# Second-layer attentions reordered: all tanh sums on GpSimd, softmax kept in PSUM, the maximum subtracted in sixteen 128-wide exponentials

## The chip, the core and the metric

One core of a Trainium2 chip runs the whole program. The metric is the device time of one execution in microseconds. Before the change the median of three runs is 3646.58 us (3645.49 to 3646.68).

## What is computed

A decoder of two layers on x (64 sequences of 128 positions by 128 features) with a context of 77 positions per sequence: self-attention, cross-attention, butterfly feed-forward; then, in the second layer, causal self-attention with 16 heads of 64, a cross-attention of an additive kind, and a feed-forward of eight experts, of which each position uses two. After every sublayer the residual is added and each row is normalised. All data are fp32. The change concerns the second layer's two attentions alone. For one sequence they compute:

```python
# self-attention (16 heads, causal)
s = softmax(mask(x @ Wq[h] @ (x @ Wk[h]).T / 8))     # 128 x 128 per head
x = layernorm(x + concat_h(s @ (x @ Wv[h])) @ Wo)
# additive cross-attention over the 77 context positions
feat = x @ W                                         # 128 x 128
rho[f, t] = sum_d w[d] * tanh(feat[f, d] + txt[t, d]) + row_0[t]
a = softmax_t(rho)
acc_k[f] = sum_t a[f, t] * row_k[t]                  # k = 1, 2
g_k = tanh(acc_k + b_k)
x = layernorm(x + (x * g_1 + g_2))
```

`txt`, `row_0`, `row_1` and `row_2` come from the context and are laid down earlier in the program.

## The kernel before

The five stages follow each other, with a barrier between. x stays in SBUF as `x_all` (128 positions by 64 sequences by 128). The fourth stage, `attentions_1` (L1167), handles one sequence per round. It is a software pipeline: `rounds` (L43) calls `body(i, u, on)` for rounds i = 0, 1, ..., and `on(k)` is true where sequence i - k exists. `PEEL_1` = 12 rounds are written out, the others run as a loop of four, and a few rounds drain. Each engine has its own body with its own program order; semaphores tie them. Every body runs over four slots c = 0 to 3, and chunk c of the self-attention is four heads (512 columns).

Self-attention, in the terms of the code: `xs` is loaded by SP from `x_all`, turned by TensorE into bank `pM` (`pX`) and copied to `xT` (L1516). TensorE multiplies `xT` with `wa` (the product of Wq and Wk of a head) into the bank `pP` (L1342), DVE copies it to `tT` (L1580). The same single bank `pP` also takes the two halves of the values (L1347), which ScalarE copies to `v` (L1504). So queries and values follow each other through one bank, and `values` waits for `s_tT`. `scores` (L1353, L1355) adds the mask and the scores into `pS0` or `pS1`. DVE takes the negated maximum `nm` (L1601). ScalarE makes four exponentials of 128 columns from PSUM into `p` in SBUF, each with its row sum to `den` (L1474). DVE inverts `den` (L1594), GpSimd multiplies `p` with it into `pn` (L1694), TensorE turns `pn` (L1365), DVE (even chunks, L1608) and ScalarE (odd, L1511) copy `pT`, TensorE mixes the values into `pY` (L1377), ScalarE copies `yT` (L1498), TensorE projects with `wo` (L1435) into `pM`, DVE adds the residual (L1614), takes the statistics (L105, L115); GpSimd makes the inverse root (L134, L138), DVE applies the norm straight into `x_all` (L145).

Cross-attention, `BEHIND` = 4 rounds and more behind: SP loads `rows` from `x_all` when the norm is done (L1303); TensorE turns and projects it in a bank `pN` of its own (L1449, L1423), ScalarE copies `t_xT` and `feat` (L1522, L1542). The tanh of 77 x 128 columns is cut into chunks of 16 context positions, `CH`: four of 2048 columns, one of 1664. The sums `feat + txt` are made by DVE for chunks 0 and 3 (L1567) and by GpSimd for 1, 2, 4 (`ON_POOL`, L1681) into four buffers `args`; ScalarE takes tanh into three buffers `th` (L1483); TensorE reduces over d with the column `w` into `pR` (L1392). DVE copies `rho_s` (L1587), TensorE turns it (L1416), DVE adds `row_0` and takes the maximum (L1657, L1660), ScalarE the exponential with its sum (L1533), DVE the two weighted sums (L1643), ScalarE the gates (L1550), DVE the gating (L1627), residual (L1631), statistics and norm (L145). At the end of SP's program `load_ahead` (L57) loads the experts' weights for the next stage, behind SP's last round.

## Time and profile before

| what | value |
|---|---|
| median of three runs | 3646.58 us |
| profiled execution | 3650.66 us, span of its trace 3648.9 us |
| TensorE matmul, busy | 3130.1 us, 86% of the span |
| VectorE (DVE) | 2814.2 us, 77% |
| ScalarE (ACT) | 2163.2 us, 59% |
| GpSimd (POOL) | 2042.0 us, 56% |
| granted TensorE clock, mean | 0.938 |
| copy of x transposed, second layer (one per sequence) | first at 1377.5 us, last at 2942.1 us |

PE is TensorE's matmuls, PEld its weight loads. The share of an engine is an average over five stages with different limits, so the stage of the change has to be read by itself. A "round" below is the distance from one sequence's instruction to the same instruction for the next sequence. Instructions overlap a little: the next one of an engine may start before the record of the last one ends, so what an instruction takes out of its engine's time is read from start to start.

### The profile page before, as it was taken

What the parts mean: (1) busy time and instruction counts of PE and PEld (TensorE: products, weight loads), DVE (VectorE), ACT (ScalarE), POOL (GpSimd) and SP (SyncE); (2) the same over time, 40 slices, a digit from 0 to 9 for tenths busy, and PEclk for the clock granted to TensorE, in tenths of its full rate; (3) what the DMA queues carried; (4) which work ended last, traced back from release to release, by engine and by line L of the source; (5) the groups of instructions that cost most, each with busy time, mean ns of one, the idle gap of its engine ahead of it and who ended that gap; (6) DMA issues with size and microseconds to landing.
All of it is one profiled execution on the core that took longest, in us unless ns stands there. A gap on an engine that the chain in (4) does not pass through costs nothing. (4 is left out here: it accounts for less than half of the span.)

```text
span 3648.9 us, 75780 instructions
## 1 busy us (share of the span) xinstructions
PE 3130.1 (86%) x21777; PEld 2121.6 (58%) x21777; DVE 2814.2 (77%) x5119; ACT 2163.2 (59%) x6152; POOL 2042.0 (56%) x1982
## 2 busy tenths in 40 slices
PE   6999999999786499999998989899999886399993
PEld 3555555555563368666666666666666653377772
DVE  5888888888677654899999999999999996234444
ACT  4666666666574235877777777777777774033331
POOL 4667667666335212865656565666665664375335
PEclk9999999999898799999999999999999995599996
DMA  1100000002114110000000000000000002033332
GB/s 48 47 4 4 5 4 5 4 5 80 66 39 147 62 45 10 14 11 14 11 12 10 13 10 13 10 13 10 13 10 13 10 11 54 23 108 95 84 86 70
DMA packets 167618, 118.08 MB, mean 32 GB/s; under 512 B 49483, under 2 KB 152459, under 8 KB 167179
## 3 DMA queue, kind: packets, MB, share of 16 engines
q1 hardware_dynamic: 149248, 92.70, 9.5%
q0 software_dynamic: 8192, 16.79, 1.5%
q10 hardware_dynamic: 9995, 6.54, 0.6%
q8 instruction: 66, 1.08, 0.1%
q14 instruction: 117, 0.96, 0.1%
HBM read 58.87 MB, written 36.14 MB: 26 GB/s over the span
## 5 line engine op out<-in xcount | busy, mean ns | idle before, releaser
L1483 ACT ACTIVATE t_th<-t_args 128x2048 f32<-128x2048 f32 (+1 forms) x320 | 593.2, 1856 | 303.6 <-DVE t_args L1567 289.3
L1681 POOL TENSOR_TENSOR t_args<-t_feat,t_txt 128x2048 f32<-128x2048 f32 (+1 forms) x192 | 659.9, 3438 | 15.0 <-ACT t_th L1483 15.0
L1567 DVE TENSOR_TENSOR t_args<-t_feat,t_txt 128x2048 f32<-128x2048 f32 x128 | 647.4, 5058 | 4.3 <-issue 1.1
L1694 POOL TENSOR_TENSOR s_pn<-s_p,s_rden 128x512 f32<-128x512 f32 x256 | 268.2, 1048 | 644.5 <-DVE s_rden L1594 644.5
L478 ACT ACTIVATE a_pe<-a_pS,a_nmx 128x128 f32<-128x128 f32 x1024 | 290.8, 366 | 284.5 <-DVE a_nmx L416 284.2
L1474 ACT ACTIVATE s_p<-s_pS,s_nm 128x128 f32<-128x128 f32 x1024 | 364.4, 380 | 28.4 <-DVE s_nm L1601 28.4
L1392 PE MATMUL t_pR<-t_th,t_wz 128*32 128x512 f32 (+1 forms) x2560 | 350.4, 623 | 30.4 <-ACT t_th L1483 29.0
L566 POOL TENSOR_TENSOR a_kr<-a_kT,a_hmask 64x1024 f32<-64x1024 f32 x128 | 277.8, 2170 | 123.0 <-ACT a_kT L506 118.0
L1342 PEld LDWEIGHTS s_pP_<-s_xT,s_wa 128*128 128x128 f32 x2048 | 256.6, 196 | 112.2 <-issue 108.6
L301 PE MATMUL a_pS<-a_kr,a_ql 128*128 128x512 f32 x512 | 272.1, 613 | 34.2 <-ACT a_pe L478 27.9
L1342 PE MATMUL s_pP_<-s_xT,s_wa 128*128 128x128 f32 x2048 | 285.5, 283 | 1.5 <-ACT s_v L1504 1.1
L1355 PEld LDWEIGHTS s_pS<-s_xT,s_tT 128*128 128x128 f32 x2048 | 268.9, 191 | 9.6
L1355 PE MATMUL s_pS<-s_xT,s_tT 128*128 128x128 f32 x2048 | 269.9, 275 | 0.0
L1347 PE MATMUL s_pP_<-s_wv,s_xT 128*128 128x512 f32 x256 | 149.4, 667 | 137.8 <-DVE s_tT L1580 137.8
L411 DVE COPY_PREDICATED a_pS<-a_beside,a_bs 128x512 f32<-128x512 uint32 x256 | 244.0, 953 | 24.6 <-issue 3.0
L305 PE MATMUL a_pU<-a_kr,a_qu 128*128 128x512 f32 x512 | 262.6, 594 | 0.0
L1580 DVE COPY s_tT<-s_pP_ 128x512 f32<-128x512 f32 x256 | 174.8, 683 | 67.7 <-PE s_pP_ L1342 65.2
L1474 ACT ACTIVATION_READ_ACCUMULATOR s_p<-s_pS,s_nm 128x1 f32 x1024 | 223.8, 219 | 0.0
L2080 DVE TENSOR_TENSOR e_h<-e_sg,e_pU 128x344 f32<-128x344 f32 x160 | 81.8, 511 | 166.3 <-PE e_pU L1911 159.8
L406 DVE COPY_PREDICATED a_pS<-a_above,a_pU 128x512 f32<-128x512 uint32 x256 | 177.5, 693 | 34.0 <-PE a_pU L305 32.3
L1961 ACT ACTIVATE e_sg<-e_pG 128x344 f32<-128x344 f32 x160 | 73.2, 457 | 218.7 <-PE e_pG L1907 218.6
L416 DVE TENSOR_REDUCE a_nmx<-a_pS 128x4 f32<-128x512 f32 x256 | 177.0, 692 | 23.5
(281 smaller groups left out, 7269.9 us busy)
## 6 DMA issues: line engine op xcount, KB each, us to landing
e_rows_in<-a_blank SPq DMA_DIRECT2D x20, 512.0 KB, 5.3
e_xb<-e_rows_in SPq DMA_DIRECT2D x40, 256.0 KB
e_rows_out<-e_yb SPq DMA_DIRECT2D x40, 256.0 KB, 2.4
t_terms<-t_row_all SPq DMA_DIRECT2D x64, 115.5 KB, 3.8
b_wu<-in_L_ffn_up_weights SPq DMA_DIRECT2D x9, 512.0 KB, 4.4
b_wd<-in_L_ffn_down_weights SPq DMA_DIRECT2D x9, 512.0 KB, 6.0
a_xs<-x_all SPq DMA_DIRECT2D x64, 64.0 KB, 1.8
c_xs<-x_all SPq DMA_DIRECT2D x64, 64.0 KB
```

The costliest lines, as they stand in the source:

```text
L301: nc.tensor.matmul(pS[c % 2][:], ql[par][:, g, :], kr[par][:, c * 512:(c + 1) * 512], start=True, stop=True)
L305: nc.tensor.matmul(pU[:], qu[par][:, g, :], kr[par][:, c * 512:(c + 1) * 512], start=True, stop=True).then_inc(s_su, 1)
L478: last = nc.scalar.activation(pe_[c][:, j * S:(j + 1) * S], pS[c % 2][:, j * S:(j + 1) * S], ACT.Exp, bias=nmx[c][:, j:j + 1])
L566: nc.gpsimd.tensor_tensor(heads(kr[par][r, g * 1024:(g + 1) * 1024], 8), spread(kT[par][r, :], 8, 1), spread(hmask[r, :], S, 2), ALU.mult) ...
L1342: last = nc.tensor.matmul(pP[:, j * S:(j + 1) * S], wa[:, HQ * c + j, :], xT[q][:], start=True, stop=True)
L1355: last = nc.tensor.matmul(pS[c % 2][:, j * S:(j + 1) * S], tT[c % 2][:, j * S:(j + 1) * S], xT[par][:], start=False, stop=True, skip_group ...
L1392: last = nc.tensor.matmul(pR[32 * j:32 * j + 32, 0:w * S], wz[:, 31 - r:63 - r], th[TH[k]][:, b0:b0 + w, :].rearrange("p t f -> p (t f)"), ...
L1474: last = nc.scalar.activation(p[c][:, j * S:(j + 1) * S], pS[c % 2][:, j * S:(j + 1) * S], ACT.Exp, bias=nm[c % 2][:, j:j + 1], accum_out= ...
L1483: nc.scalar.activation(th[TH[k]][:, 0:nt, :], args[BUFFER[k][0]][:, 0:nt, :], ACT.Tanh).then_inc(c_th, 1)
L1567: nc.vector.tensor_tensor(args[BUFFER[k][0]][:, 0:nt, :], spread(feat[par][:], nt, 1), spread(txt[ring][:, t0:t0 + nt], S, 2), ALU.add).th ...
L1681: nc.gpsimd.tensor_tensor(args[BUFFER[k][0]][:, 0:nt, :], spread(feat[par][:], nt, 1), spread(txt[ring][:, t0:t0 + nt], S, 2), ALU.add).th ...
L1694: nc.gpsimd.tensor_tensor(heads(pn[cc % 2][:], HQ), heads(p[cc][:], HQ), spread(rden[cc][:], S, 2), ALU.mult).then_inc(s_pn, 1)
```

## The change

The function `attentions_1` is rewritten; the arithmetic of the layer stays. Part by part:

- All five sums `feat + txt` are on GpSimd, each chunk in a buffer `args[k]` of its own. Tanh is taken in place, so the `th` buffers go. GpSimd's waits are on the reduction of the same chunk one sequence before.
- The softmax stays in PSUM: ScalarE's four exponentials per chunk (with the maximum as bias) write back to the bank `pS` that they read and no longer sum; DVE sums the keys of the four heads (`s_den`), inverts, and multiplies out of PSUM into `pn`. A pair of banks `pS` is now held until `pn` is made (`scores` waits for `s_pn`, no longer for `s_ex`).
- Values and the last query chunk have a bank of their own (`pP[1]`), queries 0 to 2 have `pP[0]`. The bank `pN` is given up: the turned rows and `pF` lie in `pM` with `pX`, `pO` and `pC`, and `middle_free` makes each of the five uses wait for the reader of the one before.
- ScalarE makes all four copies `pT` and the gating (Identity with scale and bias). GpSimd makes the second residual, the product of `ex` with the two rows (DVE sums it), and applies both norms in two steps. The first norm's result goes to `rows`, from which TensorE reads, and SP stores it into `x_all`; the load of `rows` goes. The second's goes to `xo` and SP stores that.
- Lags: the sums are 6 rounds behind as before, but chunks 3 and 4 are taken by ScalarE in the next round, and all but chunk 0 are reduced in the next round. Places in each engine's order move accordingly.
- SP waits for both last stores (`c_out`) before `load_ahead`.

The diff, cut to this:

```diff
-        pX, pO, pC = pM[:, 0:S], pM[:, 128:128 + D], pM[:, 256:256 + T2P]
-        pT_, pY, pP = (bank(f"s_p{k}_") for k in "TYP")
+        pX, pO, pC, pF = pM[:, 0:S], pM[:, 128:128 + D], pM[:, 256:256 + T2P], pM[:, 336:336 + S]
+        pT_, pY = bank("s_pT_"), bank("s_pY_")
+        pP = [bank(f"s_pP{k}") for k in range(2)]
...
+        READERS = ((c_rho, LAG_RHO), (s_xT, 0), (c_xT, LAG_ROWS), (s_y, LAG_Y), (c_feat, LAG_ROWS))
...
+        def middle_free(eng, i, use):
+
+            for k in range(1, len(READERS) + 1):
+                done, lag = READERS[use - k]
+                t = i - lag - (1 if use - k < 0 else 0)
+                if not isinstance(t, int) or 0 <= t < n:
+                    eng.wait_ge(done, t + 1)
+                    return
...
+                if on(LAG_ROWS):
...
+                    if awaited(t - 3):
+                        sp.wait_ge(c_mul, t - 3)
...
+                if on(LAG_NORM):
                     sp.wait_ge(norm["normed"], t + 1)
-                    sp.dma_start(rows[par][:], x_all[:, bass.ds(t, 1), :].rearrange("s b d -> s (b d)")).then_inc(c_x[par], 16)
+                    sp.dma_start(x_all[:, bass.ds(t, 1), :].rearrange("s b d -> s (b d)"), rows[par][:]).then_inc(c_kept[par], 16)
+                if on(LAG_Z):
...
+                    sp.wait_ge(norm_c["normed"], t + 1)
+                    sp.dma_start(x_all[:, bass.ds(t, 1), :].rearrange("s b d -> s (b d)"), xo[q][:]).then_inc(c_out[q], 16)
+            rounds(sp, n, LAG_Z, body, PEEL_1)
+            for k in range(2):
+                sp.wait_ge(c_out[k], 16 * (n // 2))
             load_ahead(sp, s_ahead, ahead)
...
             def turn_queries(a, q, c):
                 if c == 0:
                     pe.wait_ge(s_xT, a + 1)
-
-                if c in (0, 3):
-                    if awaited(4 * a + c):
-                        pe.wait_ge(s_tT, 4 * a + c)
+                    if awaited(4 * a - 1):
+                        pe.wait_ge(s_tT, 4 * a - 1)
+                elif c == 3:
+                    pe.wait_ge(s_v, 2 * a + 2)
                 else:
-                    if awaited(2 * a + c):
...
+                    pe.wait_ge(s_tT, 4 * a + c)
...
+                    last = nc.tensor.matmul(pP[c // 3][:, j * S:(j + 1) * S], wa[:, HQ * c + j, :], xT[q][:], start=True, stop=True)
                 last.then_inc(s_tq, 1)
...
             def values(a, q, k):
-                pe.wait_ge(s_tT, 4 * a + k + 1)
...
+                if k == 0:
+                    if awaited(4 * a):
+                        pe.wait_ge(s_tT, 4 * a)
+                else:
+                    pe.wait_ge(s_v, 2 * a + 1)
+                nc.tensor.matmul(pP[1][:], xT[q][:], wv[:, k * 512:(k + 1) * 512], start=True, stop=True).then_inc(s_vp, 1)
...
             def scores(x, par, c):
                 pe.wait_ge(s_tT, 4 * x + c + 1)
                 if awaited(4 * x + c - 1):
-                    pe.wait_ge(s_ex, 4 * x + c - 1)
+                    pe.wait_ge(s_pn, 4 * x + c - 1)
...
             def turn_probs(x, c):
                 pe.wait_ge(s_pn, 4 * x + c + 1)
...
                 for c in range(4):
                     if on(1):
                         turn_queries(i - 1, q, c)
+                    if c == 0 and on(LAG_RHO):
...
+                        pe.wait_ge(c_rs, t + 1)
+                        middle_free(pe, i, 0)
...
                     lag, cc = back(c, 1)
                     if on(lag):
                         scores(i - lag, (par + lag) % 2, cc)
-                    if c == 2 and on(BEHIND + 3):
...
+                    if c == 2 and on(LAG_ROWS):
...
+                        pe.wait_ge(norm["normed"], t + 1)
+                        middle_free(pe, i, 2)
+                        nc.tensor.transpose(pX, rows[q][:], ident[:]).then_inc(c_xp, 1)
...
                     if on(1) and c < 2:
                         values(i - 1, q, c)
+                    if c == 0 and on(LAG_RED):
+                        reduce(i - LAG_RED, 1)
+                        reduce(i - LAG_RED, 2)
                     lag, cc = back(c, 3)
                     if on(lag):
                         turn_probs(i - lag, cc)
...
+                    if c == 1 and on(0):
...
+                        middle_free(pe, i, 1)
+                        nc.tensor.transpose(pX, xs[par][:], ident[:]).then_inc(s_xp, 1)
+                    if c == 2 and on(LAG_Y):
...
                         pe.wait_ge(s_yT, 2 * t + 2)
+                        middle_free(pe, i, 3)
...
                     if on(2):
                         mix(i - 2, par, c)
...
+                    if c == 3 and on(LAG_ROWS):
...
+                        pe.wait_ge(c_xT, t + 1)
+                        middle_free(pe, i, 4)
+                        nc.tensor.matmul(pF, wf[:], rowsT[q][:], start=True, stop=True).then_inc(c_fg, 1)
+                    if c == 1 and on(LAG_RED):
+                        reduce(i - LAG_RED, 3)
+                    if c == 2 and on(LAG_RED):
+                        reduce(i - LAG_RED, 4)
+                    if c == 3 and on(LAG_SUMS):
+                        reduce(i - LAG_SUMS, 0)
+            rounds(pe, n, LAG_RHO, body, PEEL_1)
...
             def exps(x, c):
                 act.wait_ge(s_nm, 4 * x + c + 1)
                 for j in range(HQ):
-                    last = nc.scalar.activation(p[c][:, j * S:(j + 1) * S], pS[c % 2][:, j * S:(j + 1) * S], ACT.Exp,
-                                                bias=nm[c % 2][:, j:j + 1], accum_out=den[c][:, j:j + 1])
+                    head = pS[c % 2][:, j * S:(j + 1) * S]
+                    last = nc.scalar.activation(head, head, ACT.Exp, bias=nm[c % 2][:, j:j + 1])
                 last.then_inc(s_ex, 1)
...
+            def tanh(t, k):
+                act.wait_ge(c_sum, NCH * t + k + 1)
+                nc.scalar.activation(args[k][:], args[k][:], ACT.Tanh).then_inc(c_th, 1)
...
+                    if c == 0 and on(3):
+                        mixed_out(i - 3, q, 1)
+                    if c == 2 and on(2):
+                        mixed_out(i - 2, par, 0)
+                    if c == 0 and on(LAG_Z):
...
+                        act.wait_ge(c_acc, t + 1)
+                        act.wait_ge(c_rd, t + 1)
...
+                    if c == 0 and on(LAG_RED):
+                        tanh(i - LAG_RED, 3)
+                    if c == 1 and on(LAG_RED):
+                        tanh(i - LAG_RED, 4)
+                    if c == 2 and on(LAG_SUMS):
+                        tanh(i - LAG_SUMS, 0)
+                    if c == 3 and on(LAG_SUMS):
+                        tanh(i - LAG_SUMS, 1)
+                    if c == 2 and on(LAG_ROWS):
+                        t = i - LAG_ROWS
+                        act.wait_ge(c_xp, t + 1)
...
+                        nc.scalar.copy(rowsT[q][:], pX).then_inc(c_xT, 1)
                     if on(1) and c < 2:
                         a = i - 1
...
+                        nc.scalar.copy(v[q][:, c * 512:(c + 1) * 512], pP[1][:]).then_inc(s_v, 1)
+                    lag, cc = back(c, 1)
+                    if on(lag):
+                        exps(i - lag, cc)
+                    if c == 1 and on(LAG_RHO):
...
+                        nc.scalar.activation(ex[par][:], rho[par][:, 0:T2], ACT.Exp, bias=nmx[par][:],
+                                             accum_out=dens[par][:]).then_inc(c_ex, 1)
+                    if c == 1 and on(LAG_Z):
+                        t = i - LAG_Z
+                        act.wait_ge(c_g, t + 1)
+                        act.wait_ge(c_kept[q], landed(t, q))
+                        if awaited(t - 1):
+                            act.wait_ge(c_z2, t - 1)
+                        nc.scalar.activation(z[q][:], x_all[:, bass.ds(t, 1), :].rearrange("s b d -> s (b d)"), ACT.Identity,
+                                             bias=g[q][:, 1:2], scale=g[q][:, 0:1]).then_inc(c_z, 1)
...
+                        nc.scalar.copy(feat[q][:], pF).then_inc(c_feat, 1)
+                    if c == 3 and on(LAG_SUMS):
+                        tanh(i - LAG_SUMS, 2)
...
+            def below_max(x, c):
+                dve.wait_ge(s_s, 4 * x + c + 1)
+                if awaited(4 * x + c - 1):
+                    dve.wait_ge(s_ex, 4 * x + c - 1)
+                nc.vector.tensor_reduce(nm[c % 2][:], heads(pS[c % 2][:], HQ), AX, ALU.max, negate=True).then_inc(s_nm, 1)
+
+            def normalise(x, c):
+                s3 = heads(pS[c % 2][:], HQ)
+                dve.wait_ge(s_ex, 4 * x + c + 1)
+                nc.vector.tensor_reduce(den[c % 2][:], s3, AX, ALU.add).then_inc(s_den, 1)
+                dve.wait_ge(s_den, 4 * x + c + 1)
+                nc.vector.reciprocal(rden[c % 2][:], den[c % 2][:]).then_inc(s_rd, 1)
+                dve.wait_ge(s_rd, 4 * x + c + 1)
+                if awaited(4 * x + c - 1):
+                    dve.wait_ge(s_tp, 4 * x + c - 1)
+                nc.vector.tensor_tensor(heads(pn[c % 2][:], HQ), s3, spread(rden[c % 2][:], S, 2), ALU.mult).then_inc(s_pn, 1)
 
...
+                        below_max(i - lag, cc)
...
+                    lag, cc = back(c, 2)
+                    if on(lag):
+                        normalise(i - lag, cc)
...
+                    if c == 3 and on(LAG_RHO):
+                        t = i - LAG_RHO
+                        dve.wait_ge(c_mul, t + 1)
...
+                        nc.vector.tensor_reduce(acc[par][:], scr[par][:], AX, ALU.add).then_inc(c_acc, 1)
+                    if c == 2 and on(LAG_Z):
+                        t = i - LAG_Z
+                        dve.wait_ge(c_z2, t + 1)
+                        norm_measure(nc, dve, norm_c, t, q, z2[q][:])
...
+                if k == 0:
+                    pool.wait_ge(c_feat, t + 1)
+                    terms_loaded(pool, t, ring)
+                if awaited(NCH * (t - 1) + k + 1):
+                    pool.wait_ge(c_red, NCH * (t - 1) + k + 1)
+                nc.gpsimd.tensor_tensor(args[k][:], spread(feat[par][:], nt, 1),
+                                        spread(txt[ring][:, t0:t0 + nt], S, 2), ALU.add).then_inc(c_sum, 1)
...
+            def norm_put(parts, centred, t, par, out, y):
...
+                nc.gpsimd.tensor_tensor(centred[par][:], y, parts["mv"][par][:, 0, 0:1].broadcast_to([S, D]),
+                                        ALU.subtract).then_inc(parts["centred"], 1)
...
+                nc.gpsimd.tensor_tensor(out[par][:], centred[par][:], parts["rstd"][par][:, 0:1].broadcast_to([S, D]),
+                                        ALU.mult).then_inc(parts["normed"], 1)
...
+                if on(LAG_NORM):
+                    norm_put(norm, yc, t, par, rows, y[par][:, 0, :])
+                if on(LAG_SUMS):
+                    sums(i - LAG_SUMS, par, (u + 2) % 4, 0)
+                    sums(i - LAG_SUMS, par, (u + 2) % 4, 1)
+                if on(LAG_Z):
...
+                    pool.wait_ge(c_z, t + 1)
...
+                    nc.gpsimd.tensor_tensor(z2[q][:, 0, :], z[q][:], x_all[:, bass.ds(t, 1), :].rearrange("s b d -> s (b d)"),
+                                            ALU.add).then_inc(c_z2, 1)
+                if on(LAG_RHO):
...
+                    pool.wait_ge(c_ex, t + 1)
...
+                    nc.gpsimd.tensor_tensor(scr[par][:], spread(ex[par][:], 2, 1), terms[u][:, 1:3, 0:T2], ALU.mult).then_inc(c_mul, 1)
+                if on(LAG_SUMS):
+                    sums(i - LAG_SUMS, par, (u + 2) % 4, 2)
+                    sums(i - LAG_SUMS, par, (u + 2) % 4, 3)
+                if on(LAG_Z):
...
+                    norm_put(norm_c, zc, t, q, xo, z2[q][:, 0, :])
+                if on(LAG_SUMS):
+                    sums(i - LAG_SUMS, par, (u + 2) % 4, 4)
```

## Rows read from the trace of the kernel before

**Rows 1.** Stretch, busy PE, PEld, DVE, ACT, POOL (instructions), granted clock, DMA share, GB/s.

```profile
100.00:900.00 800.00, 757.52 (x4852) 434.58 (x4851) 694.76 (x1358) 516.09 (x1697) 546.10 (x679) 1.00 0.03 10
...
1612.80:2942.10 1329.30, 1202.13 (x9591) 842.51 (x9590) 1234.31 (x1683) 969.34 (x2552) 804.57 (x561) 0.97 0.06 12
```

**Rows 2.** Copies of x transposed: ns min/median/max, first and last start.

```profile
L1516 ACT COPY s_xT<-s_pM x7: 267/273/326, 1377.5 to 1465.5; 128x128 f32<-128x128 f32 x7
...
L1516 ACT COPY s_xT<-s_pM x52: 267/269/273, 1612.8 to 2942.1; 128x128 f32<-128x128 f32 x52
```

**Rows 3.** Waits from 1612.8 to 2942.1 us: total us, times, longest.

```profile
ACT t_th L1483 <- DVE t_args L1567: 244.7, 102, 3.7
...
PE s_pP_ L1347 <- DVE s_tT L1580: 125.0, 79, 2.2
```

**Rows 4.** Timeline of DVE: start us, duration us, instruction.

```profile
2402.03 5.07 DVE L1567 TENSOR_TENSOR t_args<-t_feat,t_txt 128x2048 f32<-128x2048 f32 x1
...
2407.70 0.65 DVE L1601 TENSOR_REDUCE s_nm<-s_pS 128x4 f32<-128x512 f32 x1
...
2422.05 3.58 DVE L1643 CUSTOM_DVE_ANT_0 t_scr<-t_ex,t_terms 128x77 f32<-128x77 f32 x1
```

**Rows 5.** Timeline of POOL, the same stretch.

```profile
2407.86 1.04 POOL L1694 TENSOR_TENSOR s_pn<-s_p,s_rden 128x512 f32<-128x512 f32 x1 [2.91 <-DVE s_rden L1594]
...
2412.04 0.22 POOL L134 TENSOR_SCALAR s_vare<-s_mv 128x1 f32<-128x1 f32 x1
...
2412.88 3.61 POOL L1681 TENSOR_TENSOR t_args<-t_feat,t_txt 128x2048 f32<-128x2048 f32 x1
...
2421.85 3.68 POOL L1681 TENSOR_TENSOR t_args<-t_feat,t_txt 128x2048 f32<-128x2048 f32 x1
```

**Rows 6.** Timeline of PE, same stretch; in brackets idle time and releaser.

```profile
2409.28 1.05 PE L1355 MATMUL s_pS<-s_xT,s_tT 128*128 128x128 f32 x8
...
2410.93 1.12 PE L1347 MATMUL s_pP_<-s_wv,s_xT 128*128 128x512 f32 x2 [0.60 <-DVE s_tT L1580]
...
2411.89 0.60 PE L1365 MATMUL s_pT_<-ident,s_pn 128*128 128x128 f32 x4
...
2419.30 1.13 PE L1347 MATMUL s_pP_<-s_wv,s_xT 128*128 128x512 f32 x2 [1.92 <-DVE s_tT L1580]
```

**Rows 7.** Timeline of ACT, the same stretch.

```profile
2407.21 1.91 ACT L1483 ACTIVATE t_th<-t_args 128x2048 f32<-128x2048 f32 x1 [1.62 <-DVE t_args L1567]
...
2409.03 0.35 ACT L1474 ACTIVATE s_p<-s_pS,s_nm 128x128 f32<-128x128 f32 x1
...
2410.39 1.60 ACT L1483 ACTIVATE t_th<-t_args 128x1664 f32<-128x1664 f32 x1
...
2411.88 0.59 ACT L1498 COPY s_yT<-s_pY_ 128x512 f32<-128x512 f32 x1
...
2412.34 0.61 ACT L1504 COPY s_v<-s_pP_ 128x512 f32<-128x512 f32 x1
```

**Rows 8.** Timeline of ACT in the first stage: exponentials without accumulators.

```profile
501.27 1.11 ACT L478 ACTIVATE a_pe<-a_pS,a_nmx 128x128 f32<-128x128 f32 x4
...
502.27 0.58 ACT L486 COPY a_pT<-a_pT_ 128x512 f32<-128x512 f32 x1
```

**Rows 9.** Single lines: duration min/median/max ns, first and last start, shapes.

```profile
L428 DVE TENSOR_TENSOR a_att<-a_pO,a_rden x64: 291/292/293, 61.0 to 948.6; 128x128 f32<-128x128 f32 x64
...
L411 DVE COPY_PREDICATED a_pS<-a_beside,a_bs x256: 699/701/2439, 35.4 to 940.6; 128x512 f32<-128x512 uint32 x128
...
L1681 POOL TENSOR_TENSOR t_args<-t_feat,t_txt x192: 2963/3607/5018, 1463.5 to 3066.5; 128x2048 f32<-128x2048 f32 x128, 128x1664 f32<-128x1664 f32 x64
```

**Rows 10.** First load of experts' weights; a stretch of busy times; last norm.

```profile
3031.24 0.48 SPq L60 DMA_DIRECT2D e_wr<-in_L_ffn_Ws  x1
...
3043.00:3044.00 1.00, 1.00 (x5) 0.37 (x2) 0.30 (x1) 0.78 (x1) 1.00 (x1) 0.63 0.48 165
...
3084.58 0.34 DVE L145 TENSOR_SCALAR x_all<-t_z,t_mv,t_rstd 128x128 f32<-128x128 f32 x1 [1.06 <-POOL t_rstd L138]
```

367 lines of the change are left out of this document (111 added, 256 removed).

## The prediction, made before the changed kernel ran

> **What bounds the kernel now.** The change touches one of five stages, the second layer's attentions, so I looked for what one of its 64 sequences costs. Listing the copies of x transposed, one per sequence, gives the period: 52 of them start between 1612.8 and 2942.1 us, so 51 rounds take 26.07 us each [rows 2]. The busy times of that stretch come next: PE 1202, DVE 1234, ACT 969, POOL 805 of 1329 us [rows 1]. DVE and PE are both above 90%; which of them bounds the other is in the waits. TensorE waits 125 us for s_tT, DVE's copy of the turned queries; ScalarE waits 245 us for DVE's sums [rows 3]. Both wait for DVE, and DVE's timeline shows why: each round holds two sums of 2048 elements, 5.07 us long, and a product of only 77 elements takes 3.58 us [rows 4]. It starts at 2422.05 and ends at 2425.6; GpSimd's sum runs from 2421.85 to 2425.5 [rows 5]. In one round the copy of tT stands behind such instructions and TensorE stops for 0.60 and 1.92 us before the values [rows 6]. So the bound is DVE's queue, a good part of it spent being held off by GpSimd, and TensorE stands close behind it.
>
> **TensorE's floor.** Its instructions stay the same in number and shape. It is busy 1202.1/51 = 23.6 us per round at a granted clock of 0.97 [rows 1]; at full clock that is 22.9. The recorded ends overlap what could follow: the scores take 1.05 us by their record but 0.89 from start to next start, and this tail is in the busy time ahead of each stop. Taken by hand over one round at full clock, 25.65 us less four stops (0.76, 2.08, and 0.4 in small ones, tails included) is 22.4. I take 22.4, with 22.9 as the other end. Of the clock: it stands at 1.00 through 800 us of the first stage, where PE is busy 95% [rows 1], and is 0.97 here, where PE stops for 1.9 us in each round. Shorter stops should bring it near 1.00.
>
> **What DVE loses and gets.** Out: two sums (10.1 us), the two held products with ex (up to 3.6), both norm outputs, half of the pT copies. In: a sum over keys and a product with 1/den for each of four chunks, both 512 wide and read from PSUM. A 512-wide PSUM instruction lasts 0.65 us and the next starts 0.6 after it [rows 4]; there are 17 of them now (4 tT, 4 maxima, 4 sums, 4 products, rho), 10.2 us, and small ones for about 2.8: 13 us of a round. Not the bound.
>
> **Can GpSimd hold the new products off?** They read scores from PSUM and 1/den from SBUF, under a GpSimd that is in a sum three quarters of the time. The first stage has the same form, its attention output out of PSUM times its own 1/den out of SBUF (L428): 64 of them, none over 293 ns, in a stage where GpSimd works 546 of 800 us [rows 1, 9]. Its predicated copy with two SBUF operands (L411) was held there, up to 2439 ns where 701 is the median [rows 9]. I take no hold. If they were held, each would wait for the rest of a 3.6 us sum. The Trainium skill (SBUF — State Buffer, Who interferes with whom) says that an instruction of VectorE with at most one SBUF input, outside its two-port modes, doesn't contend with GpSimd; by that rule the trace agrees.
>
> **ScalarE.** Tanh of 2048: the next starts 1.82 us later; of 1664: 1.49 [rows 7]. Together 4 x 1.82 + 1.49 = 8.8. Four exponentials with their accumulator reads take 1.36 from start to the next instruction [rows 7]; the first stage has the same four without accumulator: 1.00 [rows 8]. So 16 cost 4.0 in place of 5.4. Their output goes to PSUM, which no row shows: bounds are 0.12 each (a quarter of a 512-wide copy, no cost per instruction) and 0.37 (the recorded length, no overlap at all), 1.9 to 5.9 a round; I take 4.0, since input and arithmetic are those of rows 8. Eight 512-wide copies (v, yT, and all four pT now) at 0.47 [rows 7] are 3.8; gates, ex, z and three small copies 1.6. Sum 18.2 us, or 16.1 to 20.1. Not the bound by its total.
>
> **GpSimd.** Out: four products s_pn, 1.04 each. In: all five sums. A 2048-wide one lasts 3.61 [rows 5]; the 1664-wide, by its width, 2.96, just what the shortest sum shows [rows 9]. That is 4 x 3.61 + 2.96 = 17.4. Two norm roots are 0.84 each from the first to what follows [rows 5]. The four norm halves and z2 (128 wide) and the product with ex (154 wide) have no row; a line through 512 (1.04) and 2048 (3.61) gives 0.40 and 0.44. They lie between the 0.22 of a 1-wide and the 1.04 of a 512-wide [rows 5]: 1.3 to 6.2 us in all, 2.4 taken. With a few waits on its own results: 17.4 + 1.7 + 2.4 + 0.3 = 21.8 us. Under TensorE's 22.4, but only just; with every unshown operation at the 1.04 of a 512-wide it would be 25.6.
>
> **What is late next.** I laid the new orders side by side from a round's start on TensorE (0), each instruction at its distance to the next start: queries 0.89, mask and scores 1.1, values 0.85, a turn of probabilities 0.53, mix 0.59, one reduction 0.99, projection 1.88 (mask and scores, values and the turn in rows 6). From TensorE's values, which end at 2412.05, to their copy on ScalarE go 0.29 us [rows 6, 7], 0.45 from when TensorE could go on. Slot 0 takes 6.8 us and slot 1 ends its values at 9.65. ScalarE copies them from 10.1, then queues exponentials (1.0), ex and z (0.6), pT (0.47), xT (0.16), yT (0.47), one tanh (1.82), and only then rowsT, ready at 15.4. In TensorE's order the output projection comes next at 14.6, and it writes the bank pM whose other part rowsT is read from, so it waits: 0.8 us. In slot 3 the projection into pF waits for y of DVE, 0.2 us. Nothing else of TensorE's waits ends late: tanh 0 needs its sum at 13.3 and has it at 7.2, tanh 2 to 4 have 2 us or more to spare, the softmax cycle through a pair of banks (scores 1.1, maximum, exponentials, sum, inverse, product) closes in about 5 us where two slots last 10. GpSimd waits for z (ScalarE's slot 1) about 2 us and makes it good in its own slack of 1.7. Round = 22.4 + 0.8 + 0.2 = 23.4.
>
> SP's queue: the load of t_xs is replaced by a store of rows to x_all, and a second store follows GpSimd's last norm of the round. Behind that wait stands the next load of xs, needed some 9 us later; cover enough for a landing of 2 to 4 us. Edits at nothing else: terms semaphores, one buffer of args per chunk (each reduced before its next sum, by 3 us or more).
>
> **Ends of the stage.** First seven copies of xT: 88 us for six rounds, self-attention alone, where TensorE is already dense; no change. The six rounds after, up to 1612.8, take 147.3 us [rows 2] and should take 134 (19.5, 21.5, 22.8, then 23.4 each): -13. From the last xT at 2942.1 to the last norm's end at 3084.9 are 142.8 us now [rows 2, 10]: the last rounds were short since two engines shared the sums. GpSimd alone needs 5 rounds of 21.8 and two of 20, less the 11 us by which that count starts before xT, then a chain of about 12 us: 149.5, so +7. Last, the experts' weights: now loaded from 3031.2, their data ends in the window 3043 to 3044, hidden under the stage [rows 10]. The new SP program waits for both last stores first, so that 12.4 us plus a store's 2 to 3 stands open behind the stage: +15.
>
> **Sum.** Against the profiled execution (3650.7 us, its span 3648.9 and 1.8 around it; the median of the runs shown is 4.1 lower): 51 x (26.07 - 23.4) = -136; -13, +7, +15: -127, so 3523, and 3519 on the scale of the median. I write 3520.
>
> **Rivals.**
> *TensorE at its floor* (exponentials into PSUM cheaper, rowsT in time): 22.4 to 22.9 a round. 57 rounds at 0.5 to 1.0 less: 3463 to 3490. Against it: the wait for rowsT is made of rows, and only 0.5 of it is in the exponentials. 12%.
> *The products are held by sums.* Each product then lasts until the sum ends, half of 3.6 us in the mean. DVE has 10 us to spare, so what counts is the latest: the maxima and exponentials behind it come up to 1 us late in one or two slots a round. 23.9 to 25.0 a round, 57 x 0.5 to 1.6: 3548 to 3611. For it: the 3.58 of rows 4 shows what a hold does. Against it: L428 in rows 9. 12%.
> *Slower: GpSimd takes TensorE's place.* The place is its sums; with a round of R on GpSimd the gain 57 x (26.07 - R) meets the cost 22 + 7 x (R - 21.8) at R = 25.3, that is where a 2048-wide sum takes 3.61 + (25.3 - 21.8)/4.8 = 4.34 us; above that the kernel is slower. The longest of 192 sums took 5.02 us, and the median is 3.61 [rows 9]; all four over 3.8 us lay over a sum of DVE's, which the change removes. If sums took 4.56, GpSimd's round is 26.4: 57 x 0.3 + 22 + 7 x 4.6 = 71 us more, 3718. The Trainium skill (GPSIMD Engine Reference, Elementwise — side-by-side cycle accounting) has such a case: it gives 4497 ns for an addition of 2048 fp32 elements; by that figure the time would be about 3700, and the rows here, 3.61 us for the same size, speak against it. 8%.
> *The change pays off less through unseen waits or half-clock stretches.* These last cost 0.4 us a round now; at the same rate 57 x 0.4 = 23 us, 3543. This lies within my forecast.
>
> **How the numbers follow.** Forecast (rounds 22.9 to 23.9, with exponentials at 0.37 each giving one late group, +0.5): 3490 to 3548, 62%. Floor 12%, held products 12%, slow sums 8%, something unseen that makes rounds of 24 to 25.5 us 6%. The range 3465 to 3590 takes in the forecast, the floor and over half of the held case: a little over 8 in 10. A measurement of this kernel can tell 0.2%, about 7 us: faster 0.90, same 0.01, slower 0.09.
>
> **What would show it.** Period of the xT copies 23.4; TensorE's wait before the output projection (yT times wo) put down to ACT, about 0.8 us; no wait of the values (L1347 of before) for s_tT; no DVE instruction over 1 us in the stage; GpSimd's sums at 3.6 and back to back; four exponentials within 1.0 to 1.1; PE clock over 0.98; 15 us between the last norm and the next stage's first matmul. A period over 25, or sums over 4.4, makes it wrong.

## The result, and the profile after

| | before | changed | ratio, 95% interval |
|---|---|---|---|
| median | 3646.6 us | 3683.9 us | 1.010, 1.0082 to 1.0117 |
| span of the profiled execution | 3648.9 us | 3682.2 us | |
| granted TensorE clock, mean | 0.938 | 0.931 | |

The changed kernel is 1.0% slower, where 3.5% faster was forecast. The first view to read is again the busy time of the stretch between the 13th and the last copy of xT, 51 rounds, which answers to [rows 1] (stretch, busy PE, PEld, DVE, ACT, POOL, granted clock, DMA share, GB/s):

```profile
1607.60:2949.00 1341.40, 1222.04 (x9591) 845.93 (x9590) 690.44 (x1530) 962.57 (x1889) 1080.03 (x766) 0.95 0.08 15
```

The rounds take 1341.4/51 = 26.3 us, a little more than the 26.07 of before, although DVE has lost 544 of its 1234 us of work. No engine but TensorE is busy above 81%, and TensorE's granted clock fell from 0.97 to 0.95. A mean hides what happens. The timeline of ScalarE, cut to the copies of xT, answers to [rows 2]:

```profile
2348.37 0.31 ACT L1529 COPY s_xT<-s_pM 128x128 f32<-128x128 f32 x1
...
2372.36 0.30 ACT L1529 COPY s_xT<-s_pM 128x128 f32<-128x128 f32 x1
...
2396.34 0.30 ACT L1529 COPY s_xT<-s_pM 128x128 f32<-128x128 f32 x1
...
2420.33 0.31 ACT L1529 COPY s_xT<-s_pM 128x128 f32<-128x128 f32 x1
...
2454.37 0.31 ACT L1529 COPY s_xT<-s_pM 128x128 f32<-128x128 f32 x1
```

Three rounds of 24.0 us and one of 34.0. The pattern holds to the end: 39 of the 51 rounds take 24.0, and 12, every fourth, take 33.3 to 34.2. Before the change no round of the loop took over 26.7 us. Four is the number of rounds in one pass of the loop. What TensorE does at the seam is in its timeline:

```profile
2430.58 1.07 PE L1377 MATMUL t_pR<-t_args,t_wz 128*32 128x512 f32 x8
2434.65 1.05 PE L1323 MATMUL s_pP<-s_xT,s_wa 128*128 128x128 f32 x6 [3.01 <-issue]
2439.38 0.80 PE L1323 MATMUL s_pP<-s_xT,s_wa 128*128 128x128 f32 x2 [3.67 <-issue]
2439.97 1.73 PE L1393 MATMUL s_pM<-ident,t_rho_s 128*128 128x20 f32 x8
2441.53 0.59 PE L1339 MATMUL s_pS<-s_hide_b,s_ident_b 128*128 128x512 bf16 x1
2441.92 1.91 PE L1341 MATMUL s_pS<-s_xT,s_tT 128*128 128x128 f32 x8
```

TensorE stops for 3.01 us, makes six products of the queries (L1323), and stops again for 3.67. Both stops are put down to "issue": no wait that the profile shows. After them the same eight score products take 1.91 us where [rows 6] have 1.05, and the granted clock of the stretch is 0.59, so much of it ran at the lower level of 1.2 GHz:

```profile
2439.40:2447.00 7.60, 7.60 (x37) 4.90 (x37) 3.23 (x7) 1.34 (x5) 0.33 (x1) 0.59 0.01 2
```

By 2445.5 it is back at full speed: the sixteen reductions that start there take 1.94 us, in other rounds 1.92. From the queries to the turn of the probabilities (2434.65 to 2447.34) go 12.7 us; the same instructions take 5.7 in a round without a stop (experiment 1). So a pass pays 3.1 us for the first stop (from start to start), 3.7 for the second and 3.3 for the slower clock: the 10 us.

Next I looked at what lies in the stops. The instruction at the seam is the loop's branch in TensorE's sequencer, line L50 (duration min/median/max in ns). First the kernel before, then the changed one:

```profile
L50 PEldq COMPARE_BRANCH  x13: 83/215/215, 1701.8 to 2955.0; - x13
```

```profile
L50 PEldq COMPARE_BRANCH  x13: 83/3739/4107, 1689.8 to 2959.2; - x13
```

The branch back took 215 ns in each of 12 passes and takes 3.6 to 4.1 us now (the 83 is the last, which isn't taken). The other engines' branches stay at 45 to 56 ns in the median, 74 at most. And the table of DMA queues for the 51 rounds has a row for instructions (packets, MB, share of the engines), again first before, then after:

```profile
q8 instruction: 6, 0.10, 0.0%
```

```profile
q8 instruction: 113, 1.85, 0.6%
```

The rest of the stage is what the forecast had. Waits of the 51 rounds (total us, times, longest), and single lines:

```profile
DVE s_tT L1571 <- PE s_pP L1323: 502.6, 204, 8.3
...
POOL t_z L1670 <- ACT t_z L1516: 142.0, 52, 4.0
...
PE s_pP L1323 <- issue: 73.7, 24, 4.2
...
PE s_pM L1420 <- ACT t_xT L1491: 38.6, 51, 0.8
```

```profile
L1560 DVE TENSOR_TENSOR s_pn<-s_pS,s_rden x256: 690/691/693, 1386.5 to 2990.8; 128x512 f32<-128x512 f32 x128
```

```profile
L1637 POOL TENSOR_TENSOR t_args<-t_feat,t_txt x320: 2965/3608/3616, 1460.6 to 3086.8; 128x2048 f32<-128x2048 f32 x128, 128x1664 f32<-128x1664 f32 x32
```

DVE now waits for TensorE and not the other way round. TensorE waits twice a pass for "issue" (24 times) and once a round, 0.76 us, for the copy of rowsT. No product `s_pn` was held and no sum was longer than 3.62 us.

### The profile page after: what moved, and what is told of

It is laid out like the page before. It is cut to its first block and busy times, and to the rows that moved or that the text cites. A ratio compares the mean times of both kernels' runs of the same rounds, so it can differ in the third digit from the quotient of the medians.

```text
span 3682.2 us, 74103 instructions
## 1 busy us (share of the span) xinstructions
PE 3148.0 (85%) x21777; PEld 2124.7 (58%) x21777; DVE 2153.1 (58%) x4927; ACT 2156.5 (59%) x5320; POOL 2370.9 (64%) x2238
## 5 line engine op out<-in xcount | busy, mean ns | idle before, releaser
L1637 POOL TENSOR_TENSOR t_args<-t_feat,t_txt 128x2048 f32<-128x2048 f32 (+1 forms) x320 | 1108.6, 3480 | 99.5 <-PE t_pR L1377 99.5
L1452 ACT ACTIVATE t_args<-t_args 128x2048 f32<-128x2048 f32 (+1 forms) x320 | 605.6, 1892 | 55.1 <-POOL t_args L1637 37.7
L1571 DVE COPY s_tT<-s_pP 128x512 f32<-128x512 f32 x256 | 177.1, 692 | 589.4 <-PE s_pP L1323 589.4
L1447 ACT ACTIVATE s_pS<-s_pS,s_nm 128x128 f32<-128x128 f32 x1024 | 293.0, 372 | 221.7 <-DVE s_nm L1549 221.7
L1323 PEld LDWEIGHTS s_pP<-s_xT,s_wa 128*128 128x128 f32 x2048 | 254.1, 194 | 237.9 <-issue 236.6
L1323 PE MATMUL s_pP<-s_xT,s_wa 128*128 128x128 f32 x2048 | 306.4, 292 | 74.1 <-issue 73.7
L1377 PE MATMUL t_pR<-t_args,t_wz 128*32 128x512 f32 (+1 forms) x2560 | 343.5, 612 | 26.5 <-ACT t_args L1452 16.5
L1549 DVE TENSOR_REDUCE s_nm<-s_pS 128x4 f32<-128x512 f32 x256 | 176.5, 689 | 148.8 <-PE s_pS L1341 148.8
L411 DVE COPY_PREDICATED a_pS<-a_beside,a_bs 128x512 f32<-128x512 uint32 x256 | 242.0, 945 | 24.6 <-issue 3.0
L416 DVE TENSOR_REDUCE a_nmx<-a_pS 128x4 f32<-128x512 f32 x256 | 177.1, 692 | 23.5
L2094 POOL DMA_INDIRECT e_rows_in<-x_all,e_slot x128 | 124.0, 969 | 102.7 <-DVE e_slot L2013 63.9
L1560 DVE TENSOR_TENSOR s_pn<-s_pS,s_rden 128x512 f32<-128x512 f32 x256 | 177.0, 691 | 10.0
```

The lines of the kernel that those rows point to most:

```text
L411: nc.vector.copy_predicated(s3, spread(beside[:], HQ, 1), spread(bs[par][:, 4 * c:4 * c + 4], S, 2)).then_inc(s_pe, 1)
L1323: last = nc.tensor.matmul(pP[c // 3][:, j * S:(j + 1) * S], wa[:, HQ * c + j, :], xT[q][:], start=True, stop=True)
L1377: last = nc.tensor.matmul(pR[32 * j:32 * j + 32, 0:w * S], wz[:, 31 - r:63 - r], args[k][:, b0:b0 + w, :].rearrange("p t f -> p (t f)"), s ...
L1447: last = nc.scalar.activation(head, head, ACT.Exp, bias=nm[c % 2][:, j:j + 1])
L1452: nc.scalar.activation(args[k][:], args[k][:], ACT.Tanh).then_inc(c_th, 1)
L1637: nc.gpsimd.tensor_tensor(args[k][:], spread(feat[par][:], nt, 1), spread(txt[ring][:, t0:t0 + nt], S, 2), ALU.add).then_inc(c_sum, 1)
```

## The experiments

All times are set beside runs of the kernel before on the same chip. In short, with the place of the loop's first instruction in a piece of 256 instructions (16384 bytes, 64 for each) and the place of its end counted from that piece's start; how the places are found stands in experiments 1 to 3:

| kernel | loop from, to | packets in the 51 rounds | branch, median ns | time, us | ratio |
|---|---|---|---|---|---|
| before | 38, 1674 | 6 | 215 | 3646.6 | 1 |
| before, 200 added | 238, 1874 | 113 | 3522 | 3714.5 | 1.019 |
| changed | 242, 1870 | 113 | 3739 | 3683.9 | 1.010 |
| changed, 10 added | 252, 1880 | 113 | 3836 | 3691.7 | 1.012 |
| 18 added | 4, 1632 | 6 | 208 | 3572.1 | 0.979 |
| 32 added | 18, 1646 | 5 | 208 | 3570.9 | 0.980 |
| 16 rounds peeled | 22, 1650 | 12 | 208 | 3563.7 | 0.977 |
| 160 added | 146, 1774 | 5 | 208 | 3582.6 | 0.982 |
| 176 added | 162, 1790 | 5 | 208 | 3582.8 | 0.982 |
| 182 added | 168, 1796 | 5 | 208 | 3583.5 | 0.983 |
| 190 added | 176, 1804 | 5 | 208 | 3589.5 | 0.984 |
| 198 added | 184, 1812 | 113 | 4829 | 3675.8 | 1.008 |
| 208 added | 194, 1822 | 113 | 4047 | 3658.1 | 1.003 |

**1. Is it the place of the code?** The theory: not the changed work but where its loop came to lie in TensorE's instruction stream. The edit adds instructions ahead of the loop, waits for a semaphore that is long set; two waits make one instruction, so 65 in place of one are 32 more:

```diff
             pe.wait_ge(s_wa, 4)
             pe.wait_ge(s_b, 2)
-            pe.wait_ge(c_set, 1)
+            for _ in range(65):
+                pe.wait_ge(c_set, 1)
```

> The changed kernel with 32 instructions more on TensorE's queue ahead of the loop of stage 4: waits for a semaphore that is long set, two to an instruction, so the loop's own code is the same and only moves 32 places. In the trace of the changed kernel the rounds of the loop take 24.0 us, but every fourth, the first of a pass of the loop, takes 34: TensorE's branch back lasts 3.6 to 4.1 us (0.215 before the change) and after six products TensorE stops again for 3.7. Each pass also fetches nine packets of 16384 bytes over the instruction queue; the kernel before fetches none there. Theory A (place): the loop's code is kept on the chip when it lies within seven pieces of 256 instructions; its 1628 instructions began some 15 ahead of the end of a piece and so lay in eight. 32 places later they begin 17 into a piece and lie in seven. Then the branch takes 0.2 us, no packets are fetched in the loop, all rounds take 24.0 and 12 passes save 10 us each: 3684 - 120 + 1.6 at most for the added waits = 3560 to 3570 (ratio to the kernel before 0.977). Theory B (the stop has to do with the changed work: registers, number of semaphores, or an engine that comes late at the loop's end): nothing changes, 3684 (1.010). Theory C (fetches are there but the stop is by something else): packets go, the stop stays.

Measured: 3570.9 us (ratio 0.9795, 0.9779 to 0.9812). 113 us of 3684 gone with nothing changed in the work. The branch, and the rounds:

```profile
L50 PEldq COMPARE_BRANCH  x13: 76/208/215, 1689.5 to 2846.5; - x13
```

```profile
1607.30:2836.30 1229.00, 1177.78 (x9590) 818.29 (x9589) 690.35 (x1530) 957.62 (x1888) 1079.64 (x766) 1.00 0.08 15
```

The 51 rounds take 24.1 us, 24.0 for three and 24.2 to 24.7 for the one at the seam, and the clock stands at 1.00. The instruction queue moves 5 packets there.

> As before with 160 added instructions. Theory A: the loop begins at 145 of a piece, 145 + 1628 = 1773 is under 7 x 256 = 1792: still in seven pieces, no fetches in the loop, rounds of 24.0; 3565 plus what the waits cost (at most 160 x 0.05 = 8 us, ahead of the first sequence): 3560 to 3575, ratio 0.978. If it is not the number of pieces but the distance of the loop's head from a piece's end (a head with less than some dozens of instructions behind it), this one and the one with 208 are both cured. Theory B: 3684 to 3692, ratio 1.010 to 1.012.

> As before with 208 added instructions. Theory A: the loop begins at 193 of a piece, 193 + 1628 = 1821 is over 1792: eight pieces again, so the fetches are back (some nine packets a pass), the rounds at the loop's head cost 10 us more, and the time is 3684 plus at most 10 us for the waits, ratio 1.010 to 1.013. Head-near-the-end theory: cured, 3560 to 3575. Theory B: 3684 to 3694, the same as theory A, which is why it is sent with the other two.

Measured: 3582.6 (0.9824) and 3658.1 (1.0029, 1.0018 to 1.0041). So 160 added instructions are a good place again and 208 a bad one. That there is something periodic in the place is clear from this; that it isn't the added waits that cure is clear from 208. Their own price was put too low: with 160 the first copy of xT starts 15.8 us later (1390.2 for 1374.4), and in the trace they start 0.105 us apart; with 32 it starts no later. With 208 the size of the stop was over-stated, 30.2 to 30.7 us for the round at the seam and not 34: the timeline of TensorE shows one stop where the changed kernel has two.

```profile
2325.84 2.00 PE L1324 MATMUL s_pP<-s_xT,s_wa 128*128 128x128 f32 x8 [3.37 <-issue]
2327.63 1.73 PE L1394 MATMUL s_pM<-ident,t_rho_s 128*128 128x20 f32 x8
```

**2. The same harm to the kernel before.** The same edit with 200 instructions in the kernel before, whose work is untouched.

> The kernel before, with 200 added instructions of the same kind ahead of its loop. Theory A: its 1636 instructions begin at 37 of a piece and end at 1673, in seven pieces; 200 places later they begin at 237 and end at 1873, in eight. So the kernel before should get the fetches and the stops that the changed one has: a branch back of 3.6 to 4.1 us in place of 0.215, about 110 more packets, and some 7.5 us of stop and slower clock in each of 12 passes, of which DVE's slack (its queue is full) gives nothing back: 80 to 120 us more, 3730 to 3765, ratio 1.022 to 1.033. Theory B (the stop belongs to the changed work): only the waits, 3647 to 3657, ratio 1.000 to 1.003.

Measured: 3714.5 us (1.0185, 1.0168 to 1.0202), 68 us more than the kernel before and 15 under the range. Only a part of this is the stops': the added instructions delay the first copy of xT by 18.9 us (1396.4 for 1377.5), and the 51 rounds take 1376.5 us for 1329.3, 47 more or 3.9 in each pass. So the stops cost about half of what was written; the round at the seam is 29.3 to 31.4 us, not 34, where its neighbours take 25.7 to 26.4. That DVE's queue, which bounds this kernel, takes up the rest is likely, but no run separates it. Branch, instruction queue over its 51 rounds, and TensorE at a seam:

```profile
L50 PEldq COMPARE_BRANCH  x13: 83/3522/4002, 1722.3 to 3022.8; - x13
```

```profile
q8 instruction: 113, 1.85, 0.6%
```

```profile
2376.43 1.15 PE L1343 MATMUL s_pP_<-s_xT,s_wa 128*128 128x128 f32 x8 [2.20 <-issue]
2379.81 0.60 PE L1354 MATMUL s_pS<-s_hide_b,s_ident_b 128*128 128x512 bf16 x1 [2.23 <-issue]
```

The picture of the changed kernel, in the kernel before: 47 us for the place alone. This shows that the change's own dataflow has no part in the stops.

**3. Where the pieces end.** Between the branch's end and the second stop TensorE starts 14 instructions in the changed kernel, in each of 12 passes; in the kernel before with 200 added it is 18, again in all 12, at a second stop of 0.8 to 2 us. Ahead of the loop the program of the kernel before has 52 instructions of TensorE more than the changed one, and 200 are added: 252 more, four short of 256, and four more instructions to the stop. So a piece is 256 instructions, as the packets' size says too, and the changed loop's head lies at 256 - 14 = 242. The next two stand on both sides of this edge.

> The changed kernel with 10 added instructions: the head of the loop moves from 242 to 252 of a piece, four instructions ahead of its end; the loop ends at 1880. Place theory: bad as the changed kernel itself, branches of 3.6 to 4.1 us and a second stop, now after 4 instructions instead of 14; 3680 to 3690, ratio 1.010. If the piece's end lies elsewhere than the count of 14 instructions says (as the kernel with 182 allows), 3571 (0.980).

> The changed kernel with 18 added instructions: the head at 260 - 256 = 4, the first piece that the loop touches is the next one, and it ends at 1632 of it. Place theory: no fetches in the loop, 3565 to 3572, ratio 0.979; eight instructions of difference to the last are worth 115 us. If the head needs more room than this, 3680.

Measured: 3691.7 (1.0115) and 3572.1 (0.9788). With 10 added, exactly 4 instructions lie between the branch and the second stop, in all 12 passes. The timeline of TensorE with 10 added: one product, and the stop.

```profile
2333.29 0.37 PE L1324 MATMUL s_pP<-s_xT,s_wa 128*128 128x128 f32 x1 [2.79 <-issue]
2337.74 1.86 PE L1324 MATMUL s_pP<-s_xT,s_wa 128*128 128x128 f32 x7 [4.08 <-issue]
```

Eight instructions are worth 120 us here. The other edge:

> The changed kernel with 176 added instructions. What it and the next tell apart is a sharp edge at a piece's end from a gradual cost. In the trace of the changed kernel TensorE does just 14 instructions between the branch's end and the second stop, in all 12 passes, so the head lies at 242 of 256. With 176 more it lies at 162, and 162 + 1628 = 1790 is two short of 7 x 256 = 1792. Place theory with seven pieces kept: no packets in the loop, branches of 0.2 us, rounds of 24.0: 3583 as with 160 instructions, plus 1 to 2 for the waits, 3582 to 3588 (ratio 0.982). If the fetcher needs some of the piece behind the loop's end, the stops are back here already: 3650 to 3660 (1.001).

> The changed kernel with 182 added instructions, six more than the last. The loop lies from 168 to 1796, four instructions into an eighth piece. Place theory: some nine packets a pass and one stop of 3 to 4 us at the branch (the head's piece has 88 instructions, enough to reach the next piece without a second stop, as with 208): rounds at the head of a pass of 30, 3655 to 3660, ratio 1.002; six instructions cost 70 us. If the edge is not sharp or lies between 1796 and 1822: 3583 to 3590 (0.982).

Measured: 3582.8 and 3583.5 (0.9824, 0.9828). The second was a miss: a loop that ends four instructions into an eighth piece is still kept. The edge lies higher:

> The changed kernel with 190 added instructions: the loop from 176 to 1804 (182 instructions, ending at 1796, were still good; 208, ending at 1822, were bad). If the edge is where the eighth piece's first instructions come in, say within 8 of 1796: bad, 3655. If the edge is at 1808 or later: good, 3583.

> The changed kernel with 198 added instructions: the loop from 184 to 1812. With the last this brackets the upper edge to eight or ten instructions: bad (3657) if the edge lies between 1796 and 1812, good (3584) if between 1812 and 1822.

Measured: 3589.5 (0.9835) and 3675.8 (1.0075, 1.0052 to 1.0098). Good up to an end at 1804, bad from 1812: seven pieces, 1792 instructions, and 12 to 20 more. The branch with 190 and with 198 added:

```profile
L50 PEldq COMPARE_BRANCH  x13: 76/208/215, 1709.7 to 2866.8; - x13
```

```profile
L50 PEldq COMPARE_BRANCH  x13: 83/4829/5253, 1706.7 to 2952.1; - x13
```

**4. The head's place, or the loop's extent?** All these loops are of one length, so "head below 176 to 184" would say the same. Two loops of other lengths, at a good head and at the bad one of the changed kernel. Longer:

```diff
                 q = 1 - par
+                if not isinstance(i, int):
+                    for _ in range(100):
+                        pe.wait_ge(c_set, 1)
                 for c in range(4):
```

> Tells the head's place from the loop's extent. The kernel with 18 added instructions (head at 4 of a piece, good), with 201 instructions more inside the loop (waits for a semaphore long set, at the start of each pass's rounds): 1829 instructions, from 4 to 1833. Extent theory (the loop must end by some 1804 to 1812 counted from the start of the piece that holds its head): bad, some nine packets a pass in the loop, over 100 in the stage, and a branch of 3 to 5 us. Head theory (a head ahead of place 176 to 184 is good, whatever the length): good, 5 to 10 packets, branches of 0.2 us. The time is only a look: the added waits cost 0.1 us each where TensorE is the bound (a start of the stage 15.8 us later with 160 of them), 20 us a pass, so 3810 without the stops and 3880 with them.

Shorter:

```diff
-                        for m in range(8):
-                            last = nc.tensor.matmul(pO, yT[q][:, m, :], wo[:, m, :], start=(m == 0), stop=(m == 7))
+                        ms = range(8) if isinstance(i, int) else range(1)
+                        for m in ms:
+                            last = nc.tensor.matmul(pO, yT[q][:, m, :], wo[:, m, :], start=(m == 0), stop=(m == len(ms) - 1))
```

> The other side. The changed kernel with the head where it is (242, bad), but in the looped rounds only one of the eight products of the output projection is made, so seven eighths of that projection are left out there: 1516 instructions, from 242 to 1758. Extent theory: good, no packets in the loop, branches of 0.2 us and no second stop after 14 instructions, although the head is as close to a piece's end as before; rounds of 24.0 less 7 x 0.24 = 22.4, 3684 - 115 - 48 x 1.6 = 3492. Head theory: the stops stay, 3607.

Measured: 4032.5 us, 113 packets in the rounds and a branch of 3.7 us in the median; 3483.7 us, 5 packets and 208 ns. The branch of the longer loop, then of the shorter:

```profile
L50 PEldq COMPARE_BRANCH  x13: 83/3667/4057, 1722.5 to 3308.3; - x13
```

```profile
L50 PEldq COMPARE_BRANCH  x13: 76/208/215, 1683.0 to 2759.4; - x13
```

Each of the two was run once; the packets and the branches leave no doubt. The extent decides, not the head's place. The longer one took 150 us more than was written: its rounds away from the seam take 31.1 to 32.8 us, 7.7 more than 24.0 where 5 were put. The trace tells how they divide. The 50 waits of a round start 0.105 us apart for most, as ahead of the loop, and last 5.2 to 5.5 us in all; TensorE's matmuls stand 4.3 to 4.5 us for them. Behind this the products from the queries to the turn of the probabilities take 8.5 to 10.1 us where they take 5.7 at full speed: 3 to 4 more, at a granted clock that is 0.86 over the rounds. So what was left out is not a higher price of the waits but the slower clock that follows each stop, here in every round.

**5. The same cure without added instructions.** 16 peeled rounds in place of 12 move the head by 1572 instructions.

```diff
-    PEEL_1 = 12
+    PEEL_1 = 16
```

> The changed kernel with 16 peeled rounds of stage 4 in place of 12, and nothing added. The four more rounds are 1572 instructions of TensorE, so the loop's head moves by 1572 - 6 x 256 = 36 places, from some 241 to 21 of a piece. Place theory: the loop lies in seven pieces again, no packets in the loop, the branch takes 0.2 us and there are 11 passes: rounds of 24.0, 3565 to 3575, as with the 32 added instructions (3570.9; ratio 0.979). Rival (what cured the kernel was what the added waits do to the start, not the place): the stops stay, 3672 to 3684.

Measured: 3563.7 us (0.9765, 0.9749 to 0.9782), 1.3 under the range. Here the rounds at the seam take 24.0 like the others; why they take 24.1 to 24.8 with added instructions stays open. The first four of the 51 rounds are written out here, their code comes in for the first time (12 packets in place of 5), and they too take 24.0.

**6. The two terms that cost something in the forecast.** On the kernel with 32 added instructions: the loads of the experts' weights issued ahead of the last nine rounds, and the copy of rowsT ahead of tanh 0.

```diff
+                if isinstance(i, int) and i == n:
+                    for dst, src in ahead:
+                        sp.dma_start(dst, src).then_inc(s_ahead, 16)
                 if on(LAG_Z):
...
-            load_ahead(sp, s_ahead, ahead)
+            sp.wait_ge(s_ahead, 16 * len(ahead))
```

> Based on the kernel with 32 added instructions (3570.9). The experts' weights are asked for on SP's queue ahead of the last nine, peeled rounds; only the wait for them stays at the end. In the trace of that kernel the last norm ends at 2990.8, the loads are issued at 2992.7 and stage 5 begins at 3006.7; before the change the gap is 1.5 us. If the exposed load is what the 15.9 us are: stage 5 begins some 4 us behind the last norm (the last store still has to land), 12 us less: 3557 to 3562, ratio 0.976. If the load under the stage's end disturbs it (its queue is SP's, with the last stores behind it): up to 10 us of this come back, 3560 to 3571.

```diff
+                    if c == 2 and on(LAG_ROWS):
...
+                        nc.scalar.copy(rowsT[q][:], pX).then_inc(c_xT, 1)
                     if c == 2 and on(LAG_SUMS):
                         tanh(i - LAG_SUMS, 0)
                     if c == 3 and on(LAG_SUMS):
                         tanh(i - LAG_SUMS, 1)
-                    if c == 2 and on(LAG_ROWS):
...
-                        nc.scalar.copy(rowsT[q][:], pX).then_inc(c_xT, 1)
```

> Based on the kernel with 32 added instructions (3570.9). On ScalarE's queue the copy of rowsT stands ahead of tanh 0 of its slot, not behind it. In the trace TensorE stands 0.75 us a round ahead of the output projection, and has done so for that copy. Theory (the wait is a term of its own, the rest is TensorE's): rounds of 23.2 to 23.3 in place of 24.0, 57 rounds: 43 us less, 3524 to 3532, ratio 0.967. Rival (ScalarE now waits for TensorE's turn of the rows and is 1 us later with the tanh, the exponentials and the copy of the turned probabilities behind it, so another wait takes its place): rounds of 23.7 to 24.5, 3550 to 3600. If GpSimd with 21.8 us a round were nearer to its limit than its 2.3 us of waiting says, rounds stay above 23.6.

> Both edits together on the kernel with 32 added instructions. They lie at different places, so they should add: 3571 - 12 - 43 = 3516 (3510 to 3522), ratio 0.964; faster than both the kernel before and the changed one. If each has its rival, 3545 to 3590.

Measured: 3555.5 (0.9747), 3522.9 (0.9657) and 3511.6 us (0.9627, 0.9611 to 0.9643): -15, -48 and -59. The last is 3.7% faster than the kernel before. TensorE at the output projection, with 32 added instructions alone:

```profile
2309.10 2.02 PE L1421 MATMUL s_pM<-s_wo,s_yT 128*128 128x128 f32 x16 [0.75 <-ACT t_xT L1492]
```

With the copy moved, the row has no wait in it:

```profile
2303.77 2.02 PE L1421 MATMUL s_pM<-s_wo,s_yT 128*128 128x128 f32 x16
```

Rounds are 23.2 to 23.3 and the 51 of them take 1187 us. ScalarE waits 1 us for TensorE's turn of the rows instead, which costs nothing.

**7. What ScalarE's exponentials cost.** One exponential of 512 without the maximum in place of the four:

```diff
-                for j in range(HQ):
-                    head = pS[c % 2][:, j * S:(j + 1) * S]
-                    last = nc.scalar.activation(head, head, ACT.Exp, bias=nm[c % 2][:, j:j + 1])
-                last.then_inc(s_ex, 1)
+                nc.scalar.activation(pS[c % 2][:], pS[c % 2][:], ACT.Exp).then_inc(s_ex, 1)
```

> Based on the kernel with 32 added instructions. One exponential of 512 without a subtracted maximum in place of four of 128 with it: DVE still takes the maxima, but the subtraction, a part of the computation, is left out. Measures what the sixteen exponentials cost ScalarE (four last 1.11 us and the next starts 1.0 after the first; one 512-wide should start the next after 0.5, so 2 us a round less) and whether that lies on the path. Theory: TensorE's queue sets the round and ScalarE has 3.5 us of waiting a round, so only the 0.75 us ahead of the output projection can shrink, since the copy of rowsT there stands behind exponentials (slot 1's 0.5 us less): rounds of 23.5 to 24.0, 3543 to 3571, ratio 0.971 to 0.979. Rival (the exponentials bound the round): 2 us a round, 3457 to 3475, ratio 0.95.

Measured: 3534.1 us (0.969, 0.9673 to 0.9706), under the theory's range and far above the rival's. Rounds are 23.4 to 23.5, and TensorE's wait for rowsT shrank from 0.75 to 0.22: that is the whole 0.5 us a round. What I left out is the 0.4 us at the seam, which went too (12 x 0.4 = 5), and some 3 us at the start. The sixteen small exponentials cost the kernel 37 us, and moving one copy, in experiment 6, gives 48 with all of them in place.

**8. How near GpSimd stands to the bound.** On the fastest kernel, three additions of 512 elements more on GpSimd in each round:

```diff
                 if on(LAG_SUMS):
+                    for k in range(3):
+                        nc.gpsimd.tensor_tensor(junk[k][:], junk_in[:], junk_in[:], ALU.add)
                     sums(i - LAG_SUMS, par, (u + 2) % 4, 0)
```

> The kernel with 32 added instructions and both edits (3511.6, rounds of 23.26), with three additions of 512 elements more on GpSimd in each round, ahead of the sums of a sequence, into tiles nobody reads: 1.04 us each, 3.1 a round. It measures how near GpSimd stands to the bound: its instructions of a round take 21.6 us and it waits 1.65 for z. If that wait is all its slack, rounds become 21.6 + 3.1 = 24.7: 57 to 59 rounds of 1.5 more and the end of the stage 7 x 3.1 more, 85 to 110 us, 3597 to 3622. If the wait for z doesn't shrink but moves along (z comes later by the same), up to 3.1 a round, 3690. If GpSimd has slack that the trace doesn't show: 3512 to 3535.

Measured: 3601.7 us (0.9876), 90 more, rounds of 24.4 to 24.7. GpSimd's timeline: the three take 3.0 us, and the second residual (L1678), which had waited 1.65 us for z, follows the sums at once.

```profile
2313.30 3.03 POOL L1670 TENSOR_TENSOR t_junk<-t_junk_in 128x512 f32<-128x512 f32 x3
2316.29 7.17 POOL L1643 TENSOR_TENSOR t_args<-t_feat,t_txt 128x2048 f32<-128x2048 f32 x2
2323.42 0.46 POOL L1678 TENSOR_TENSOR t_z<-t_z,x_all 128x128 f32<-128x128 f32 x1
```

24.6 - 3.0 = 21.6 us is GpSimd's own round, and 1.65 is all its slack in a round of 23.26.

## Why the prediction was wrong, step by step

Where the time went, in us of the profiled executions (the forecast's terms; the changed kernel; the changed kernel with 32 added instructions):

| part | forecast | changed | 32 added |
|---|---|---|---|
| up to the first copy of xT | 0 | -3.1 | -3.1 |
| first 12 rounds | -13 | -2.1 | -2.4 |
| 51 rounds | -136 | +12.1 | -100.3 |
| last copy of xT to last norm | +7 | +11.7 | +11.6 |
| last norm to next stage | +15 | +14.8 | +14.8 |
| rest | 0 | -0.1 | -1.7 |
| sum | -127 | +33.3 | -81.0 |

**The step that failed** is "TensorE's instructions stay the same in number and shape", from which the floor was taken. The products do (9591 records of matmuls in the 51 rounds before and after), the instructions around them don't: the code ahead of the loop got 52 instructions shorter and the loop itself eight. So the loop, which had reached from 38 to 1674, now reaches from 242 to 1870, over the edge between 1804 and 1812. The prediction had no term for where code lies: it put the fetching of code at nothing. This costs 113 us (experiment 1): without it the change is 76 us faster than before, with it 37 slower. It was in none of the rivals, and the 6% kept for something unseen ended at rounds of 25.5 us; they took 26.3 in the mean. "Unseen waits or half-clock stretches" stood at 23 us, as a rate taken over from before, and inside the forecast; nothing in it was a mechanism. The trace of before had the two rows that could have raised the question: the branch of 215 ns, and an instruction queue with 6 packets in 51 rounds, that is, a loop of 1636 instructions that is kept. The edge itself no row of it shows.

**TensorE's floor of 22.4** was 0.6 too low. The queries (L1323) were put at 0.89 from start to next start. In the round of before from which I took the distances they take 0.89 behind single transposes but 1.00 behind a reduction or a mix, and in the new order all four stand behind those: 4 x 0.11 = 0.4. TensorE's timeline with 32 added instructions, where this is to be read:

```profile
2300.35 1.16 PE L1324 MATMUL s_pP<-s_xT,s_wa 128*128 128x128 f32 x8
2301.35 0.38 PE L1340 MATMUL s_pS<-s_hide_b,s_ident_b 128*128 128x512 bf16 x1
```

The rest is the output projection with 1.95 for 1.88 and one pair of values with 0.95 for 0.85. With it the round is 24.0 and not 23.4: 57 rounds, 34 us, the greater part of what separates 3571 from 3520. The other end of the range of this step, 22.9, was the nearer one: with the wait for rowsT gone a round takes 23.26 (experiment 6), 0.2 of it the forecast wait for y.

**TensorE's wait for rowsT**, forecast 0.8 us in each round: 0.76 in the changed kernel, 0.75 with 32 added. Right, with its cause, and worth more than its sum said when taken away: 48 us and not 43.

**DVE** 13 us a round: 690/51 = 13.5. Right, and it waits 502 us for TensorE.

**Products held by GpSimd's sums**, taken as none: all 256 took 690 to 693 ns. Right. The Trainium skill (SBUF — State Buffer, Who interferes with whom) has it that an instruction of VectorE with at most one SBUF input, outside its two-port modes, doesn't contend with GpSimd; the 256 products agree.

**Exponentials into PSUM**, 1.0 us for four, with 0.12 and 0.37 each as ends: from start to the next instruction they take 1.01 us (2422.92 to 2423.93). The middle value was right; from start to start, writing to PSUM neither saves nor costs anything against the 1.00 of [rows 8].

```profile
2422.92 1.19 ACT L1447 ACTIVATE s_pS<-s_pS,s_nm 128x128 f32<-128x128 f32 x4
2423.93 0.69 ACT L1524 COPY s_pT<-s_pT_ 128x512 f32<-128x512 f32 x1
```

**GpSimd** 21.8 us a round: 21.6 by experiment 8. Its sums take 3.608 us in the median and 3.616 at most, so the slower rival, which needed 4.34, had no ground; that the kernel came out slower all the same has nothing to do with it. The wait for z is 2.5 to 2.7 us where about 2 was forecast, and it is covered.

**The clock** "over 0.98": 0.95 in the changed kernel, 1.00 with 32 added. The reasoning (shorter stops bring it up) was right where the stops stay under a microsecond; the two stops of 3 to 4 us at the seam, which it didn't have, brought it down.

**Start.** First six rounds taken as unchanged: they take 92.2 us for 88.0; why, no run here takes apart. The next six take 141.0 for 147.3, with rounds of 24.0 in them and not 23.4. So -2 and not -13.

**End.** +7 forecast, 11.7 measured: from the last copy of xT to the end of the last sum go 140.8 us where my count gave 137.5, and from there 13.7 and not 12.

**The exposed load** was forecast with 15 and cost 14.8. GpSimd at the end of the stage, then SP:

```profile
3103.11 0.40 POOL L1648 TENSOR_TENSOR t_xo<-t_zc,t_rstd 128x128 f32<-128x128 f32 x1
3119.40 0.10 POOL L120 MEMSET e_power<- 128x4 f32 x1 [15.88 <-POOLq L2139]
```

```profile
3105.39 0.33 SPq L60 DMA_DIRECT2D e_wr<-in_L_ffn_Ws  x1
```

With the loads issued earlier the gap is 3.2 us, and the median is 15 us lower (experiment 6).

So every term of the round that a row of before carried came out within 0.7 us, and the forecast still had the wrong sign. What failed was an assumption without a row.

## What to carry to other kernels

After any edit, look at two rows before the arithmetic of the change: the packets of the instruction queue in the loop's stretch and the duration of each engine's branch back. If code comes in once per pass, the loop lies badly, and the time compared is not that of the edit; moving the loop by some dozens of instructions, peeling a few more rounds, or a shorter body settles it. For a sum of TensorE's instructions take the distance that each has behind its new neighbour, and a wait forecast in the sum is worth an edit of its own: one copy moved ahead of a tanh gave 48 us.

## What the runs showed of the hardware that I had not expected

- TensorE's code comes in pieces of 16384 bytes (the size of every packet), 256 instructions (experiment 3). A loop was kept on the chip as long as it ended no more than 1804 instructions behind the start of the piece that holds its head, and was fetched anew in each pass, nine packets, from 1812 on. This edge was closed in with a loop of 1628 instructions; those of 1516, 1636 and 1829 fall on the side that it gives. All of this is shown on TensorE only.
- A loop that isn't kept stops TensorE at the branch, for 2.7 to 4.6 us between its matmuls, and a second time for 0.8 to 4.4 us if the head's piece holds only a few instructions (4, 14, 18; with 62 or 72 there is no second stop). Some 3 us more go to a granted clock near 0.6 behind the stops. In all this is 3.9 us a pass in the kernel before and 5.9 to 10.3 in the changed one. Straight-line code of the same engine came in without such stops: in experiment 5 the four written-out rounds take 24.0 us like the looped ones. The Trainium skill (Runtime: NRT & Kernel Launch, The ~15µs preamble/postamble breakdown) says that instructions are prefetched by the hardware without an instruction of the program; the straight-line rounds agree, and the branch back to code that isn't there is where the runs show a price.
- Waits for a semaphore that is long set are not free on TensorE: they start 0.105 us apart (two waits to an instruction), ahead of the loop (160 of them) and inside it (50 a round). A stop of more than 4 us that they made was followed by another 3 to 4 us lost to the slower clock.
